# Tightening the landing wait between groups of four gathers in the attention stream of a GNN kernel

## The chip, the core and the metric

The kernel runs on one core of a Trainium2 chip. The metric is the device time of one execution in microseconds. The kernel before takes 6764.24 us, the median of three runs that lie between 6754.37 and 6793.64 us.

The core's engines are named as in the profile: PE (matmuls; PEld is its weight load), DVE (vector), ACT (scalar), POOL (GpSimd) and SP (which here only issues plain DMAs). POOL issues the indirect DMAs, the gathers.

## What is computed

Four graph layers run one after the other over 6250 nodes with 128 features and 100000 edges sorted by destination, each followed by a layer norm: a transformer convolution done twice (with 4 heads), an MLP over summed edge features, a relation attention with 16 edge types, and a weighted RGCN done twice. The change touches the transformer convolution:

```
def _transformer_conv(x, src, dst, ea, Wq, bq, Wk, bk, Wv, bv, We, Ws, bs, H, C):
    q = (x @ Wq + bq).reshape(n, H, C)
    k = (x @ Wk + bk).reshape(n, H, C)
    v = (x @ Wv + bv).reshape(n, H, C)
    e = (ea @ We).reshape(-1, H, C)
    kj = k[src] + e
    vj = v[src] + e
    alpha = einsum('ehc,ehc->eh', q[dst], kj) / sqrt(C)
    p = exp(alpha - segment_max(alpha, dst)[dst])
    w = p / segment_sum(p, dst)[dst]
    out = segment_sum(vj * w, dst)
    return out + x @ Ws + bs
```

`k[src]` and `v[src]` are the gathers: for each edge, one row of 256 float32 numbers (v and k side by side) is fetched from a table in HBM.

## The kernel before

The edges lie in 784 tiles of 128. The function `conv_stream` runs once for each of the two convolutions ("layer 1" and "layer 2" below). Inside it five engines run programs of their own, tied by semaphores.

**The gather (POOL, lines 853 to 898).** One indirect DMA fetches one tile: 128 rows of 1 KB, 128 KB in all, into one of 28 places of a ring in SBUF (`RING = 14` pairs of tiles). The DMAs are issued in groups of four. `borders` holds the 14 ends of the groups of a round of 56 tiles: 4, 8, ..., 56. The first DMAs of each group (the heads) count up the semaphore `landed`; the last `LATE` of each group (the tails) count up one of two semaphores `last_landed`, taken in turn by even and odd groups. `LATE` is 2. Ahead of the first DMA of a group POOL waits in this order: until ACT has taken the last tile that lay in these places of the ring (`taken`, line 871), until the tails of the group before last have landed (line 874), and until the heads of the group just issued have landed (line 880). Right behind the first DMA of the new group it counts up `pairs_in` (lines 887 to 890), by which ACT learns how many pairs of tiles are there. `pairs_by` is that number for each group: (end - LATE) // 2.

**The consumers.** The edges are worked through in 44 chunks of 10 pairs (a pair that spans two windows of 128 destination nodes stands twice, so a chunk takes 8.9 new pairs on average). For each chunk ACT copies the ten pairs out of the ring (lines 980 and 981, "the take"); ahead of every second pair it waits for `pairs_in` (line 978). DVE multiplies the keys with the queries that PE has selected by a one-hot matmul (lines 1110 and 1042), sums, and runs a segmented maximum that goes through PE transposes; ACT takes the exponential; DVE weights the values; PE sums them into windows (line 1028, and line 1025 for the edge features that only layer 1 has), and DVE adds the sums to the accumulator (line 1093). The matmul steps of a chunk run during the next chunk. The next take waits until the steps of the chunk that used its buffer are done (line 975).

**Other gathers.** Two later stages gather in groups of four as well, with a rule of their own, not touched: the relation scores (line 1892) and the RGCN (line 2259). There one semaphore counts the first three of each group and the group after it waits for all three.

The order of the work is the order in which the code is written; no planner is involved.

Of the kernel before, what the change touches and what calls it, by code (L numbers as in the profile page):

```python
# [72 lines left out]
def wait_for_step(engine, register, sig, n):  # L73

    engine.reg_alu(register, sig.at(n), 0, ALU.max)
    engine.wait_ge(sig.sem, register)


def gnn_program(nc, a, out):
# [5 lines left out]
    def signal(name):  # L85
        if name not in signals:
            signals[name] = Signal(ctx.enter_context(nc.semaphore(name)), 1 if name in FROM_ONE else HEAD_STARTS.get(name, 0))
        return signals[name]
# [6 lines left out]
    def own_register(engine, name):  # L95
        used[name] = used.get(name, 0) + 1
        return engine.alloc_register(f"{name}_{used[name]}")
# [33 lines left out]
    with ctx:  # L131
# [618 lines left out]
        def conv_stream(qsplit, acc, x_t, layer, with_edges):  # L750
# [4 lines left out]
            with done:  # L755
# [42 lines left out]
                landed, last_landed = signal("cs_landed"), (signal("cs_last_landed0"), signal("cs_last_landed1"))  # L798
                OF_ROUND = 4 * RING
                borders = list(accumulate(2 * STREAM_GROUPS))  # L800
                LATE = 2
                HEADS_C, TAILS_C = OF_ROUND - LATE * len(borders), LATE * len(borders)
                pairs_by = [(end - LATE) // 2 for end in borders]
                ring3 = ring[:, :].rearrange("p (t c) -> p t c", c=KVW)
                ring_of = lambda place, lo: ring[:, bass.ds(place * (2 * KVW), 2 * KVW)].rearrange("p (j c) -> p j c", j=2)[:, :, lo:lo + D]
                key3 = key[:, :].rearrange("p (s c) -> p s c", s=CB)
# [45 lines left out]
                with nc.Block() as block:  # L852
                    @block.gpsimd
                    def _(pool):
                        released = own_register(pool, "released")

                        def once(i, again):
                            for turn, end in enumerate(borders):
                                first = borders[turn - 1] if turn else 0
                                lap, at = 2 * i + first // (2 * RING), first % (2 * RING)  # L860
                                follows = again or turn > 0
                                if at == 0:
                                    pool.tensor_copy(idx[:, first:first + 2 * RING], idx_all[:, bass.ds(lap * (2 * RING), 2 * RING)])\
                                        .then_inc(idx_ready.sem, 1)
                                    reuses = again or first > 0
                                    if reuses:
                                        _, lasts = nc.values_load_multi_w_load_instructions(
                                            last_of[0:1, bass.ds((lap - 1) * RING, RING)], engines=(mybir.EngineType.Pool,),
                                            min_val=0, max_val=NCH * CP - 1, skip_runtime_bounds_check_because=IN_RANGE)
                                if reuses:  # L870
                                    wait_for_step(pool, released, taken, lasts[(at + end - first - 1) // 2] + 1)
                                    pool.sem_inc(issuing.sem, 1)
                                if again or turn > 1:
                                    pool.wait_ge(last_landed[turn % 2].sem, last_landed[turn % 2].at(i * (8 * TAILS_C) + 16 * LATE * (turn // 2)))
                                    pool.sem_inc(issuing.sem, 1)
                                if at == 0:
                                    pool.wait_ge(idx_ready.sem, idx_ready.at(lap + 1))
                                    pool.sem_inc(issuing.sem, 1)
                                if follows:
                                    pool.wait_ge(landed.sem, landed.at(i * (16 * HEADS_C) + 16 * (first - LATE * turn)))  # L880
                                    pool.sem_inc(issuing.sem, 1)
                                for s in range(first, end):
                                    pool.indirect_dma_start(  # L883
                                        ring3[:, s % (2 * RING), :], None, kv_table,
                                        bass.IndirectOffsetOnAxis(ap=idx[:, s:s + 1], axis=0))\
                                        .then_inc((last_landed[turn % 2] if s >= end - LATE else landed).sem, 16)
                                    if s == first and follows:
                                        ahead = pairs_by[turn - 2] if turn > 1 else pairs_by[turn - 2] - OF_ROUND // 2 if again else 0
                                        known = pairs_by[turn - 1] if turn else pairs_by[-1] - OF_ROUND // 2
                                        pool.sem_inc(pairs_in.sem, known - ahead)  # L890
                        pool.wait_ge(idx_in.sem, idx_in.at(16))
                        once(0, False)
                        with pool.Fori(1, ROUNDS) as i:
                            once(i, True)
                        pool.wait_ge(landed.sem, landed.at(ROUNDS * (16 * HEADS_C)))
                        for sig in last_landed:
                            pool.sem_inc(issuing.sem, 1)
                            pool.wait_ge(sig.sem, sig.at(ROUNDS * (8 * TAILS_C)))
                        pool.sem_inc(pairs_in.sem, OF_ROUND // 2 - pairs_by[-2])
# [1382 lines left out]
        with ExitStack() as conv:  # L2282
            qsplit = sb(conv, "qsplit", [P, NW * 3 * QW], BF16)
            with ExitStack() as inner:
                acc = sb(inner, "acc", [P, NW * (ACCW + D)])
                opening(acc)
                conv_stream(qsplit, acc, acc[:, 0:NW * P], 1, True)
                x = sb(ctx, "x", [P, NW * D], side="right")
                finish_and_keys(acc, ACCW + D, x)
            with ExitStack() as inner:  # L2290
                acc = sb(inner, "acc", [P, NW * ACCW])
                conv_stream(qsplit, acc, x, 2, False)
                y = sb(inner, "y", [P, NW * D])
                conv_finish(acc, ACCW, y, 2, True, [(y[:, :], skip_rows), (x[:, :], a["x"])])
                layer_norm(x, y)
# [111 lines left out]
```

## Time and profile before

| what | value |
|---|---|
| median of three runs | 6764.24 us |
| the profiled execution's own time | 6770.94 us |
| span of the profiled execution | 6769.2 us |
| layer 1, from the take of its third chunk to that of its 43rd | 246.17 to 1403.02 us |
| layer 2, the same stretch | 1670.15 to 2713.61 us |
| gathers of both layers | 1568, of which 784 in each |

Times within the span are counted from its start. In the rows below "idle before" is the time an engine's datapath stood empty ahead of an instruction, with what ended it; "issue" means that nothing the profile shows was waited for. A POOL row of a gather is the time in which POOL makes the descriptors; the data land later.

### The profile page before, as it was taken

The numbers are of one execution on the slowest core, as the hardware profiler recorded it, in microseconds if no ns is written. First come the engines' busy times: TensorE is split into PE (matmuls) and PEld (weight loads), VectorE is DVE, ScalarE is ACT, GpSimd is POOL, SyncE is SP. The second block draws the span as 40 slices with busy tenths as digits, with TensorE's granted clock in tenths as the row PEclk, the third lists the DMA queues.
The fourth block names the chain that finished last, engine by engine and source line by source line (L and its number), as shares of the span: only waits on it lengthen the run. The fifth ranks groups of instructions, "written<-read, shape, count | busy, mean of one in ns | idle before, by whom it ended". The sixth has DMA issues, their size and how long they took to land. (4 is left out here: it accounts for less than half of the span.)

```text
span 6769.2 us, 101647 instructions
## 1 busy us (share of the span) xinstructions
PE 3427.5 (51%) x20392; PEld 2727.9 (40%) x20393; DVE 3648.0 (54%) x8382; ACT 2124.7 (31%) x5725; POOL 3639.4 (54%) x3951
## 2 busy tenths in 40 slices
PE   6677677776666666356777323423333343323322
PEld 3566666654555555234333112323222232222222
DVE  5666666666666666577777797223323222222223
ACT  2455555533555556333444256100000020000001
POOL 2556656624666666114666232466666636666664
PEclk7777877777666666577898655766556575566665
DMA  5455555544434344112211000211111121111111
GB/s 182 134 152 152 156 152 157 156 128 125 122 119 123 116 124 122 66 38 57 60 60 60 11 0 27 87 42 45 44 45 44 44 100 43 45 44 44 45 44 50
DMA packets 371162, 569.85 MB, mean 84 GB/s; under 512 B 87174, under 2 KB 247588, under 8 KB 370468
## 3 DMA queue, kind: packets, MB, share of 16 engines
q0 software_dynamic: 140272, 311.94, 17.1%
q1 hardware_dynamic: 230708, 256.19, 11.7%
q14 instruction: 155, 1.27, 0.1%
q8 instruction: 27, 0.44, 0.0%
HBM read 508.98 MB, written 58.86 MB: 84 GB/s over the span
## 5 line engine op out<-in xcount | busy, mean ns | idle before, releaser
L883 POOL DMA_INDIRECT ring<-kv_table,idx x1568 | 1519.7, 969 | 931.7 <-issue 466.4
L2259 POOL DMA_INDIRECT rows_in<-rel_table,idx x1568 | 1486.7, 948 | 821.5 <-DMA rows_in<-rel_table,idx 431.8
L1442 PE MATMUL ps_s<-rows_in,onehot 128*128 x3520 | 719.3, 388 | 1656.1 <-SPq L2275 1413.8
L1442 PEld LDWEIGHTS ps_s<-rows_in,onehot 128*128 128x128 f32 x3520 | 670.6, 293 | 1704.8 <-issue 1703.0
L1469 DVE TENSOR_TENSOR acc<-acc,ps_s 128x128 f32 x880 | 250.7, 285 | 1460.0 <-PE ps_s L1442 1442.6
L1028 PE MATMUL ps_s<-pv,lent 128*128 128x136 f32 x3520 | 827.2, 388 | 108.8 <-DVE acc L1093 108.3
L1028 PEld LDWEIGHTS ps_s<-pv,lent 128*128 128x128 f32 x3520 | 712.4, 282 | 147.0 <-DVE acc L1093 135.1
L1451 DVE TENSOR_SCALAR onehot<-iota_row,dloc_e,ewn_e 128x128 f32<-128x128 f32 x1772 | 546.6, 357 | 218.2 <-issue 172.5
L1892 POOL DMA_INDIRECT from_src<-score_table,idx x432 | 424.4, 982 | 239.4 <-DMA from_src<-score_table,idx 117.5
L986 ACT ACTIVATE lent<-iota_row,dloc_e 128x128 f32<-128x128 f32 x1760 | 531.6, 387 | 64.5 <-DVEq L1203 64.5
L1110 DVE TENSOR_TENSOR key<-ps_q,key 128x528 f32<-128x528 f32 x440 | 306.8, 707 | 417.0 <-PE ps_q L1042 277.5
L1042 PE MATMUL ps_q<-qsplit,st 128*128 x5280 | 442.9, 239 | 152.9 <-issue 106.6
L1968 PE MATMUL ps_f<-s_split,at_lo 128*128 128x392 bf16 x2112 | 445.5, 368 | 131.5 <-DVE found L2025 126.2
L980 ACT COPY key<-ring 128x256 f32 x880 | 352.4, 400 | 472.9 <-PE ps_s L1028 407.4
L1042 PEld LDWEIGHTS ps_q<-qsplit,st 128*128 128x128 bf16 x5280 | 374.2, 106 | 223.6 <-issue 195.9
L1093 DVE TENSOR_TENSOR acc<-acc,ps_s 128x264 f32 (+1 forms) x880 | 314.0, 357 | 254.2 <-PE ps_s L1028 205.9
L1025 PE MATMUL ps_s<-eb,lent 128*128 128x128 f32 x1760 | 401.4, 368 | 90.0 <-DVE acc L1093 78.9
L2025 DVE SCALAR_TENSOR_TENSOR found<-number,pick,ps_f 128x784 f32<-128x784 f32 x352 | 356.4, 1030 | 147.8 <-PE ps_f L1968 107.4
L1939 ACT ACTIVATE spare<-found 128x784 f32<-128x784 f32 x352 | 301.6, 857 | 367.5 <-DVE found L2025 338.2
L525 ACT ACTIVATE xt<-ps_x 128x896 f32<-128x896 f32 x21 | 19.3, 917 | 1257.9 <-PE ps_x L559 1257.9
L1539 ACT ACTIVATE ln_sq<-acc,ln_mean 128x128 f32<-128x128 f32 x49 | 18.9, 386 | 1191.3 <-DVEq L1523 1191.3
L1025 PEld LDWEIGHTS ps_s<-eb,lent 128*128 128x128 f32 x1760 | 332.2, 264 | 127.0 <-DVE acc L1093 108.6
(357 smaller groups left out, 5004.1 us busy)
## 6 DMA issues: line engine op xcount, KB each, us to landing
dl_row<-dloc_slots SPq DMA_DIRECT2D x132, 640.0 KB, 3.9
eb<-in_edge_attr SPq DMA_DIRECT2D x440, 128.0 KB
ring<-kv_table,idx POOLq DMA_INDIRECT x1568
rows_in<-rel_table,idx POOLq DMA_INDIRECT x1568
flags<-flag_rows SPq DMA_DIRECT2D x88, 168.0 KB
rel_table<-y_out SPq DMA_DIRECT2D x14, 1024.0 KB, 4.3
lo_row<-lo_rows SPq DMA_DIRECT2D x44, 256.0 KB, 4.1
rel_table<-y_out SPq DMA_DIRECT2D x14, 768.0 KB, 3.5
```

The lines of the kernel that those rows point to most:

```text
L883: pool.indirect_dma_start(ring3[:, s % (2 * RING), :], None, kv_table, bass.IndirectOffsetOnAxis(ap=idx[:, s:s + 1], axis=0))\
L980: act_e.copy(key3[:, 2 * m:2 * m + 2, 0:D], ring_of(places[m], D))
L986: ins = act_e.activation(lent4[:, k, s, :], iota_row[:, :], ACT.Abs, scale=-1.0, bias=dloc_e[:, bass.ds(c * CB + s, 1)])
L1025: pe.matmul(to[:, ACCW:total], lent4[:, k, 2 * m + j, :], eb3[:, 2 * m + j, :], start=(j == 0), stop=(j == 1))
L1028: last_mm = pe.matmul(to[:, 0:ACCW], lent4[:, k, 2 * m + j, :], pv4[:, k, 2 * m + j, :], start=(j == 0), stop=(j == 1))
L1042: last_mm = pe.matmul(ps4[:, b, s, 0:QW], st3[:, q * 4 + s, :], q_of(ws[(q * 4 + s) // 2], part), start=(part == 0), stop=(part == 2))
L1442: last_mm = pe.matmul(to, one(n, j), ring_rows(places[m], j), start=(j == 0), stop=(j == 1))
L1451: last = dve.tensor_scalar(one(n, j), iota_row[:, :], dloc_e[:, cell], scale[:, cell], ALU.is_equal, ALU.mult)
L1892: pool.indirect_dma_start(from_src[:, s:s + 1], None, flat_scores, bass.IndirectOffsetOnAxis(ap=idx[:, s:s + 1], axis=0))\
L1968: last_mm = pe.matmul(ps_f[:, b * 1024 + half * 512:b * 1024 + half * 512 + COLS // 2], at_lo4[:, k, u, :], s_split[:, at:at + COLS // 2], ...
L2025: dve.scalar_tensor_tensor(found3[:, u % 4, :].rearrange("p (b c) -> p b c", b=2), numbers, pick[:, bass.ds(FETCHED + c * U + u, 1)], ps_f ...
L2259: pool.indirect_dma_start(rows3[:, t, :], None, table, bass.IndirectOffsetOnAxis(ap=idx[:, t:t + 1], axis=0))\
```

## The change

`LATE` is 1 now and is written out. So three of the four DMAs of a group count as heads and one as tail, and ahead of a group POOL waits until the first three of the group before it have landed, instead of the first two. The tail wait two groups back covers one DMA instead of two. `pairs_by` has the same values as before for these borders: (4 - 2) // 2 and (4 - 1) // 2 are both 1, (8 - 2) // 2 and (8 - 1) // 2 are both 3, and so on. So ACT is told the same numbers at the same places of the program. No instruction is added, removed or moved on any engine; only the numbers waited for, and the semaphore that the third DMA of a group counts up, are others.

```diff
-                LATE = 2
-                HEADS_C, TAILS_C = OF_ROUND - LATE * len(borders), LATE * len(borders)
-                pairs_by = [(end - LATE) // 2 for end in borders]
+                HEADS_C, TAILS_C = OF_ROUND - len(borders), len(borders)
+                pairs_by = [(end - 1) // 2 for end in borders]
...
-                                    pool.wait_ge(last_landed[turn % 2].sem, last_landed[turn % 2].at(i * (8 * TAILS_C) + 16 * LATE * (turn // 2)))
+                                    pool.wait_ge(last_landed[turn % 2].sem, last_landed[turn % 2].at(i * (8 * TAILS_C) + 16 * (turn // 2)))
...
-                                    pool.wait_ge(landed.sem, landed.at(i * (16 * HEADS_C) + 16 * (first - LATE * turn)))
+                                    pool.wait_ge(landed.sem, landed.at(i * (16 * HEADS_C) + 16 * (first - turn)))
...
-                                        .then_inc((last_landed[turn % 2] if s >= end - LATE else landed).sem, 16)
+                                        .then_inc((last_landed[turn % 2] if s == end - 1 else landed).sem, 16)
```

## Rows read from the trace of the kernel before

**Rows 1.** The page: span, busy times, the costliest groups, two DMA issues.

```profile
span 6769.2 us, 101647 instructions
...
L883 POOL DMA_INDIRECT ring<-kv_table,idx x1568 | 1519.7, 969 | 931.7 <-issue 466.4
L2259 POOL DMA_INDIRECT rows_in<-rel_table,idx x1568 | 1486.7, 948 | 821.5 <-DMA rows_in<-rel_table,idx 431.8
...
dl_row<-dloc_slots SPq DMA_DIRECT2D x132, 640.0 KB, 3.9
```

**Rows 2.** Busy time by stretch: layer 1, layer 2, RGCN (us, busy, clock, DMA).

```profile
246.00:1403.00 1157.00, 836.15 (x5927) 746.17 (x5927) 745.27 (x1561) 618.50 (x1800) 694.73 (x738) 0.78 0.52 155
1670.00:2714.00 1044.00, 677.57 (x4326) 565.83 (x4327) 693.92 (x1562) 618.84 (x1802) 692.57 (x737) 0.66 0.41 121
4350.00:5400.00 1050.00, 324.45 (x1580) 301.76 (x1579) 312.16 (x1188) 0.00 (x0) 675.72 (x747) 0.60 0.18 44
```

**Rows 3.** Timeline of ACT: first copy of four takes (start, us, idle before).

```profile
246.17 0.41 ACT L980 COPY key<-ring 128x256 f32 x1 [6.84 <-PE ps_s L1028]
...
1403.02 0.41 ACT L980 COPY key<-ring 128x256 f32 x1 [6.77 <-PE ps_s L1028]
...
1670.15 0.41 ACT L980 COPY key<-ring 128x256 f32 x1 [4.36 <-PE ps_s L1028]
...
2713.61 0.41 ACT L980 COPY key<-ring 128x256 f32 x1 [4.38 <-PE ps_s L1028]
```

**Rows 4.** Timeline of POOL in layer 2, borders of groups of four.

```profile
2044.63 0.95 POOL L883 DMA_INDIRECT ring<-kv_table,idx  x1 [0.30 <-issue]
2045.88 0.95 POOL L883 DMA_INDIRECT ring<-kv_table,idx  x1 [0.30 <-issue]
...
2068.75 0.94 POOL L883 DMA_INDIRECT ring<-kv_table,idx  x1 [2.22 <-issue]
...
2091.16 0.94 POOL L883 DMA_INDIRECT ring<-kv_table,idx  x1 [2.51 <-DMA ring<-kv_table,idx]
```

**Rows 5.** Waits of POOL, layer 2, 1670 to 2714 (total, times, longest).

```profile
POOL ring L883 <- issue: 212.0, 630, 2.3
POOL ring L883 <- ACT pv L981: 96.6, 48, 7.1
POOL ring L883 <- DMA ring<-kv_table,idx: 32.9, 24, 2.5
POOL ring L883 <- POOL idx L863: 9.4, 10, 0.9
```

**Rows 6.** Waits of POOL, layer 1, 246 to 1403.

```profile
POOL ring L883 <- ACT pv L981: 215.9, 47, 11.1
POOL ring L883 <- issue: 214.6, 637, 2.2
POOL ring L883 <- DMA ring<-kv_table,idx: 20.6, 18, 1.8
POOL ring L883 <- POOL idx L863: 10.5, 11, 1.0
```

**Rows 7.** Timeline of POOL in the RGCN, one border.

```profile
5001.83 0.94 POOL L2259 DMA_INDIRECT rows_in<-rel_table,idx  x1 [1.10 <-DMA rows_in<-rel_table,idx]
```

**Rows 8.** Waits of POOL, RGCN (4350 to 5400), then relation scores (3120 to 3740).

```profile
POOL rows_in L2259 <- DMA rows_in<-rel_table,idx: 193.2, 174, 1.9
...
POOL from_src L1892 <- DMA from_src<-score_table,idx: 106.9, 81, 3.5
```

**Rows 9.** Waits of ACT, 1640 to 2750, at the take.

```profile
ACT key L980 <- PE ps_s L1028: 181.5, 42, 4.6
```

**Rows 10.** Timeline at the head of the layers: a first take waits; the full ring.

```profile
154.71 0.40 ACT L980 COPY key<-ring 128x256 f32 x1 [4.50 <-POOLq L890]
...
219.51 0.95 POOL L883 DMA_INDIRECT ring<-kv_table,idx  x1 [30.46 <-ACT pv L981]
...
1647.24 0.95 POOL L883 DMA_INDIRECT ring<-kv_table,idx  x1 [26.44 <-ACT pv L981]
```

## The prediction

> **What bounds the kernel now.** I began with the costliest groups of the page: the gather of the changed code is POOL's largest group, 1568 instructions of 969 ns, with 931.7 us idle ahead of them [rows 1]. It lies in two stretches, one for each layer. What paces such a stretch is seen best at the takes, since each chunk has one. From the third chunk's take to the 43rd's are 40 chunks: 1156.85 us in layer 1, 28.92 us a chunk, and 1043.46 us in layer 2, 26.09 us a chunk [rows 3]. In layer 2 all 42 waits at a take end on PE's matmul steps [rows 9], as do the takes shown of layer 1 [rows 3]: today the data are there when ACT comes for them. So the loop through ACT, DVE and PE sets the period, and POOL follows.
>
> How closely it follows is in POOL's waits. In layer 2 its 1044 us are 692.6 us busy, 212.0 us in short gaps, 96.6 us waiting for ACT to free places of the ring, 32.9 us waiting for landings and 9.4 us behind the copy of the indices; this closes at 1043.5 [rows 2, 5]. Only the 96.6 us are room: 2.4 us a chunk. In layer 1 the same row has 215.9 us, 5.4 us a chunk [rows 6]. All other stages run without this code.
>
> **The change: what it costs POOL.** Nothing is issued more or less and ACT is told the same numbers of pairs. The one term is the gap at the border between two groups, 178 of which lie in each stretch (712 or 713 gathers, the sum of the counts in [rows 5, 6], divided by four).
>
> Today most borders show the gap that also stands inside a group, 0.30 us [rows 4]. From one start to the next are 1.25 us, as the two starts at 2044.63 and 2045.88 show. Call X the time from the end of a gather's POOL instruction to the start of the group that waited for its landing (the landing and POOL's restart in one). The wait is for the second of four now. Its end lies 2 x 1.25 = 2.50 us before the fourth's, so an unnoticed wait means X of at most 2.80 us, and a noticed one of gap g means X = g + 2.50. After the change the wait is for the third, which ends only 1.25 us before the fourth: the gap becomes X - 1.25. So a border that shows 0.30 us now shows at most 1.55, and one that waits for a landing now gets 1.25 us more.
>
> For the low end of X I looked for a place with the new rule. The RGCN gathers in fours, waits for the first three, and stands 1.10 us at a border [rows 7], 193.2 / 174 = 1.11 us on average, but with half the bytes per gather and DMA engines only 0.18 busy [rows 2, 8]. The relation scores have the same rule and stand 106.9 / 81 = 1.32 us on average [rows 8]. A quiet border is then between 1.11 and 1.55 us; I take 1.32, the nearest row that also has other traffic beside it. The noticed landings are dearer: 24 in layer 2 with 32.9 / 24 = 1.37 us [rows 5] become 2.62 us; 18 in layer 1 with 20.6 / 18 = 1.14 us [rows 6] become 2.39. Such late landings are no surprise in a stretch whose DMA engines are 0.41 to 0.52 busy [rows 2] and where each chunk also loads a 640 KB tile that takes 3.9 us to land [rows 1]. Those 24 stand among about 130 borders that did not wait for ACT (178 less 48), 18%; in layer 1 among 131, 14%. The shares are rough, as some rows named ACT lie inside a group. Mean gap: layer 2 0.18 x 2.62 + 0.82 x 1.32 = 1.55 us, layer 1 0.14 x 2.39 + 0.86 x 1.32 = 1.47 us.
>
> The rule of the Trainium skill, page "DMA: Bandwidth & Descriptors", section "Anatomy of one DMA — SWDGE (gpsimd) path", has an indirect DMA cost about 2.0 us plus its bytes over 436 GB/s. That makes a ring gather of 131072 bytes only 0.15 us slower than one of the RGCN, so a gap of 1.11 + 0.15 = 1.26 us at every border; with it alone, layer 2 below would come to 868.9 + 178 x 1.26 = 1093 us, 49 us longer. It has no term for the 640 KB loads beside it, and 2.51 us at a border [rows 4] is where trace and rule part, so I keep the rows.
>
> **What POOL then needs.** Layer 2: busy 692.6; 534 gaps inside groups x 0.305 (1.25 less a gather of 0.945) = 162.9; seven long gaps inside a group, one in about every second round of 56, like the 2.22 us at 2068.75 [rows 4], 7 x 1.92 = 13.4; and 178 x 1.55 = 275.9. The copies of the indices are in the busy time and their gaps count as borders. Sum 1144.8 us, against 1043.5 now: 101 us more than the loop of the other engines leaves. The 96.6 us of waits for ACT are used up first, inside this sum. From there the takes wait for POOL: POOL becomes the bound of layer 2, at 28.6 us a chunk. The ring is full at the head of the stretch (POOL had waited 26.44 us there [rows 10]), and a lead of about one group, 4 x 1.25 = 5 us, is spent before the first take is late; the last chunks, outside the stretch, add 2.5 us each, about as much. I let the two cancel: 101.
>
> Layer 1: 694.7 + 535 x 0.305 + 13.4 + 178 x 1.47 = 694.7 + 163.2 + 13.4 + 261.7 = 1133 us, against 1157. That fits, with 24 us of 1157 left, so the loop still bounds it. For single chunks that come late I put 2 us.
>
> The head of each layer costs nothing. While the ring first fills, ACT's first take waits for groups (4.50 us at 154.71) and each such wait grows by 1 us, but then POOL stands 30.46 us with a full ring, because the second take comes only after the query projection [rows 10]. At the end of each layer the last landing wait is for all DMAs in both versions: 0.
>
> If the cover of layer 1 went, at the 1.55 us of layer 2 it would need 694.7 + 163.2 + 13.4 + 275.9 = 1147 us, still covered; at the unknown's high end see the first rival.
>
> **Sum.** 101 + 2 = 103 us on the profiled execution's 6770.9 us: 6874 us. That execution lies 6.7 us above the median of the runs, so the median after is about 6867; I say 6868.
>
> **Rivals.**
> 1. Both layers become POOL-bound. If late landings fall on more borders than the waits of today show (a wait for the second hides every lateness up to 1.25 us that a wait for the third will feel), the mean gap may be 1.75. Layer 2 then needs 868.9 + 178 x 1.75 = 1180 us, +137, and layer 1 871.3 + 311.5 = 1183, +26: together 163, so 6927. For it: 0.52 of the DMA engines' time is taken in layer 1 [rows 2], and 3.5 us is the longest such wait in the scores [rows 8]. Against: only 18 borders of layer 1 wait for a landing now.
> 2. On the other side, not slower: landings as quick as in the RGCN. With at most one gather outstanding at the restart instead of two, each lands sooner and every border costs 1.11 us. Layer 2 then needs 868.9 + 197.6 = 1066.5 us, +23, less the ring's lead of 5: +18, so 6782, which is within 0.5%. It decides at a mean gap of (1043.5 - 868.9) / 178 = 0.98 us, below which POOL keeps its room. For it: the RGCN's rows are very even. Against: twice the bytes, and 2.51 us seen.
>    The Trainium skill ("DMA: Bandwidth & Descriptors", "Latency and other measured facts") says that a lighter HBM load makes the fixed cost of a DMA smaller, which is this rival's direction; no row of before shows how far it goes here.
> 3. The later arrival is hidden: DVE needs the last pairs of a take only after PE's selections, so a take may run late without moving the chunk. Then 0, 6764. Against: this hides one lateness, not a rate; POOL needs more than a chunk's time for a chunk's tiles.
> 4. Faster: fewer gathers in flight leave the DMA engines to the flags and edge loads. No engine waits visibly for these in layer 2; worth perhaps -10 us, never 34.
>
> **How the numbers follow.** 0.5% of the time, 34 us, is what a measurement of this kernel can tell from no change. Forecast 0.63 (its own range, for mean gaps of 1.35 to 1.7 in layer 2, is 6830 to 6895), rival 1 0.20, rival 2 0.10, rival 3 0.05, rival 4 0.02. The range reaches from 6800, above rival 2, to 6945, beyond rival 1. Faster 0.02; same, rivals 2 and 3 with what lies low in the forecast, 0.13; slower 0.85.
>
> **What would show it.** In the profile after: POOL's gaps at borders near 1.3 us, named as landings, about 178 of them in layer 2's stretch instead of 24, and hardly a wait for ACT there; takes in layer 2 with waits inside them released by POOL's queue, and 28 to 29 us a chunk; layer 1's chunk still at 28.9 with POOL's waits for ACT shrunk to some 20 to 40 us; every other stage as long as before. Wrong it would be if the borders measure under 1.1 us, if layer 1 also gets its waits inside takes, or if PE, standing more, is granted another clock than 0.66 in layer 2 and the loop's own period moves.

## The result, and the profile after

The changed kernel takes 6916.25 us (median of 8 runs, 6899.37 to 6930.95), the kernel before 6764.49 us in 8 runs beside them. The ratio is 1.0221, with a 95% interval of 1.0201 to 1.0241: 152 us slower by the medians. The forecast was 6868 us, 104 us slower, with a range of 6800 to 6945. The direction and the range held; the forecast had two thirds of the loss. The result lies in the range because that reached beyond the first rival; the range of the forecast itself ended at 6895 us.

The page of the changed kernel, to be read against [rows 1]:

```profile
span 6916.1 us, 101647 instructions
...
L882 POOL DMA_INDIRECT ring<-kv_table,idx x1568 | 1510.7, 963 | 1114.5 <-DMA ring<-kv_table,idx 662.8
...
L2258 POOL DMA_INDIRECT rows_in<-rel_table,idx x1568 | 1487.2, 949 | 820.5 <-DMA rows_in<-rel_table,idx 431.0
```

The line numbers are lower by one. The span is 146.9 us longer. The gathers themselves are no slower (963 ns against 969), but POOL now stands mainly on their landing: 662.8 us of its 1114.5 us of idle time. In the kernel before, waits for landings were the smallest of the three parts that the row names:

```profile
L883 POOL DMA_INDIRECT ring<-kv_table,idx x1568 | 1519.7, 969 | 931.7 <-issue 466.4 <-ACT pv L981 372.8 <-DMA ring<-kv_table,idx 68.2
```

The RGCN's gathers, not touched, stand as they stood.

First copy of the third chunk's and of the 43rd's take, timeline of ACT in each layer (start, duration, idle before), the answer to [rows 3]:

```profile
236.96 0.41 ACT L979 COPY key<-ring 128x256 f32 x1 [5.73 <-PE ps_s L1027]
...
1431.34 0.41 ACT L979 COPY key<-ring 128x256 f32 x1 [5.51 <-PE ps_s L1027]
...
1704.80 0.40 ACT L979 COPY key<-ring 128x256 f32 x1 [4.37 <-PE ps_s L1027]
...
2858.64 0.41 ACT L979 COPY key<-ring 128x256 f32 x1 [4.18 <-PE ps_s L1027]
```

Layer 1 takes 1194.4 us for its 40 chunks, where it took 1156.9: 37.5 us more. Layer 2 takes 1153.8 us where it took 1043.5: 110.4 us more. Together 147.9 us, the whole of the longer span. So two numbers are to be explained, one for each layer.

POOL's waits in these two stretches, layer 1 first (total, times, longest), the answer to [rows 6] and [rows 5]:

```profile
POOL ring L882 <- DMA ring<-kv_table,idx: 325.2, 169, 3.7
POOL ring L882 <- issue: 178.8, 519, 2.2
POOL ring L882 <- ACT pv L980: 9.0, 17, 2.2
...
POOL ring L882 <- DMA ring<-kv_table,idx: 280.7, 167, 4.2
POOL ring L882 <- issue: 180.0, 511, 2.3
POOL ring L882 <- ACT pv L980: 11.5, 27, 3.6
```

Nearly every border waits for a landing now, 169 and 167 times, where it was 18 and 24 times. POOL's waits for ACT, which were its room, are gone in both layers (215.9 to 9.0 us, 96.6 to 11.5 us). POOL is the bound of both.

ACT shows the other side. Its waits in layer 1, then in layer 2:

```profile
ACT key L979 <- PE ps_s L1027: 224.1, 40, 7.0
...
ACT key L979 <- POOLq L889: 79.0, 33, 5.6
...
ACT key L979 <- POOLq L889: 180.3, 59, 4.8
ACT key L979 <- PE ps_s L1027: 150.7, 35, 4.4
```

Line 889 is POOL's count of pairs. In the kernel before no take of layer 2's stretch waited for it [rows 9], and none of layer 1's, whose takes waited for PE alone:

```profile
ACT key L980 <- PE ps_s L1028: 214.8, 40, 6.9
```

Now takes stop for the pairs to come, 59 times in layer 2 and 33 times in layer 1. One such take in layer 2, timeline of ACT:

```profile
2099.71 0.40 ACT L979 COPY key<-ring 128x256 f32 x1 [4.36 <-POOLq L889]
...
2105.91 0.40 ACT L979 COPY key<-ring 128x256 f32 x1 [2.43 <-POOLq L889]
...
2111.94 0.40 ACT L979 COPY key<-ring 128x256 f32 x1 [4.70 <-POOLq L889]
```

The stops are 6.2 and 6.0 us apart, one group of POOL's.

How late a border is depends on what else moves. Timeline of POOL and of SP's queue in layer 2:

```profile
2122.72 0.68 SPq L907 DMA_DIRECT2D flags<-flag_rows  x1
...
2123.93 1.09 POOL L882 DMA_INDIRECT ring<-kv_table,idx  x1 [1.29 <-DMA ring<-kv_table,idx]
...
2126.59 0.35 SPq L903 DMA_DIRECT2D dl_row<-dloc_slots  x1
2127.82 0.95 POOL L882 DMA_INDIRECT ring<-kv_table,idx  x1 [0.30 <-issue]
2132.36 0.94 POOL L882 DMA_INDIRECT ring<-kv_table,idx  x1 [3.59 <-DMA ring<-kv_table,idx]
```

The border at 2123.93 is a quiet one with 1.29 us. SP then loads flags and the 640 KB of `dl_row`, and the next border costs 3.59 us. Sorting the borders by the DMA packets that SP's queue started from 0.5 us before to 1.8 us after the end of the third gather: 134 of 176 in layer 2 had none, and their mean gap is 1.36 us; 26 had over 400 KB, and theirs is 3.22 us. In layer 1 only 91 of 177 had none, again with 1.36 us. This sorting is a correlation; the experiments below take the loads away.

### The profile page after: what moved, and what is told of

Its sections match the earlier page's. It is cut to its first block and busy times, and to the rows that moved or that the text cites. A ratio compares the mean times of both kernels' runs of the same rounds, so it can differ in the third digit from the quotient of the medians.

```text
span 6916.1 us, 101647 instructions
## 1 busy us (share of the span) xinstructions
PE 3410.9 (49%) x20392; PEld 2720.9 (39%) x20393; DVE 3647.2 (53%) x8382; ACT 2132.6 (31%) x5725; POOL 3629.9 (52%) x3951
## 5 line engine op out<-in xcount | busy, mean ns | idle before, releaser
L882 POOL DMA_INDIRECT ring<-kv_table,idx x1568 | 1510.7, 963 | 1114.5 <-DMA ring<-kv_table,idx 662.8
```

What stands on the lines that cost most here:

```text
L882: pool.indirect_dma_start(ring3[:, s % (2 * RING), :], None, kv_table, bass.IndirectOffsetOnAxis(ap=idx[:, s:s + 1], axis=0))\
```

## The experiments

The theory (A): the only price is POOL's gap at the borders. A quiet border costs about 1.35 us instead of 0.3, whichever the layer, and what stands above that is due to the loads that SP starts beside the gathers. Rivals: layer 1's loss comes from somewhere else (B); the third landing is late by itself, because gathers queue behind each other (C); the quiet gap belongs to the stage, not to the size of the gather (D).

The times of stretches below are from the third take to the 43rd, like those above. Ratios are against the kernel before, run beside each group of experiments (medians 6758.73, 6756.01 and 6751.24 us).

**Each layer alone.**

```diff
-                LATE = 2
+                LATE = 1 if layer == 1 else 2
```

> LATE is 1 in layer 1 alone, 2 in layer 2. Theory A (the loss is POOL's added border gap, each layer on its own): layer 1 takes some 37 us more, as its 40 chunks went from 1156.9 to 1194.4 us in the changed kernel, and layer 2 stays at 1043 us, so the kernel lies 30 to 42 us above before. Theory B (what layer 1 lost comes from elsewhere, the clock or the run, and only layer 2 pays for the rule): 0 to 5 us above before.

6817.24 us, ratio 1.0073 (1.0044 to 1.0101). Layer 1's stretch is 1194.4 us, layer 2's 1051.0 us.

```diff
-                LATE = 2
+                LATE = 2 if layer == 1 else 1
```

> LATE is 1 in layer 2 alone. Theory A: 105 to 115 us above before, all of it in layer 2 (1043 to about 1154 us for 40 chunks), and together with the run of layer 1 alone it gives the whole 150 us. Theory B: 145 to 150 us above before.

6877.5 us, ratio 1.0190 (1.0168 to 1.0213). Layer 1's stretch is 1157.0 us, layer 2's 1157.7 us.

POOL's waits for landings, the run of layer 1 alone first (its layers 1 and 2), then that of layer 2 alone (the same):

```profile
POOL ring L883 <- DMA ring<-kv_table,idx: 327.8, 169, 4.0
...
POOL ring L883 <- DMA ring<-kv_table,idx: 34.4, 26, 2.3
```

```profile
POOL ring L883 <- DMA ring<-kv_table,idx: 30.3, 21, 3.4
...
POOL ring L883 <- DMA ring<-kv_table,idx: 282.6, 165, 4.2
```

Each layer pays when its own wait is the tighter one, and keeps its old time otherwise. The stretches are within 8 us of what was expected (layer 2 of the first run, 1051.0 us, is the farthest off). The timed medians are 58 and 119 us above before, both more than I had written (30 to 42 and 105 to 115); by their intervals the two losses are 30 to 68 and 114 to 144 us. They add up to 2.6%, against 2.2% for both at once, which their intervals allow. B falls: layer 1's loss is real and its own.

**Without the edge loads of layer 1.** SP issues no load of edge features after the first chunk and counts their semaphore up itself.

```diff
+                                if not first:
+                                    sp.sem_inc(e_in[half].sem, 16 * HALF)
-                                for m in range(half * HALF, (half + 1) * HALF):
+                                for m in range(half * HALF, (half + 1) * HALF) if first else ():
                                     sp.dma_start(eb3[...], a["edge_attr"][...]).then_inc(e_in[half].sem, 16)
```

> The changed kernel, but the edge features of layer 1 are loaded for the first chunk only; the loads of the other 43 chunks (10 x 128 KB each) are left out and their semaphore is counted up by SP instead. Theory A (landings get late where SP's loads share the DMA engines): the mean border gap of layer 1 falls from 1.95 us to that of layer 2, 1.7, and the kernel takes 30 to 40 us less than the changed one (about 6880). Theory C (the third landing is as late without other traffic, because the gathers queue behind each other): the mean gap stays at 1.9 to 2.0 us and the time at 6905 to 6920.

6866.47 us, ratio 1.0175 (1.0152 to 1.0198), 50 us under the changed kernel by the medians, where 30 to 40 were expected. POOL's waits for landings in layer 1, and ACT's waits for POOL there:

```profile
POOL ring L882 <- DMA ring<-kv_table,idx: 278.1, 169, 3.9
...
ACT key L981 <- POOLq L889: 44.2, 16, 4.7
```

> The same loads left out of the kernel before. Both theories: no take waits for data there, so the time stays within 5 us of before (6760 to 6770). If the edge loads hold up layer 1 in some other way, this run shows by how much and is what the other run without them is to be compared with.

6743.87 us, ratio 0.9988 (0.9974 to 1.0001): no change, though its median lies 15 us under that of before, where I had allowed 5.

The 325.2 us of landing waits in layer 1 fell to 278.1, what layer 2 has (280.7), and the layer takes 1150.5 us, as the kernel before without these loads does (1148.3). The difference between the two layers is the edge loads. With them gone, layer 1's 1.65 us per landing wait make POOL about as long as the loop: takes still stop for it 16 times and POOL has only 9.2 us of waits for ACT, but the stretch is just 2 us longer.

**A smaller load of destination numbers.**

```diff
-                            sp.dma_start(dl_row[:, :], dloc_slots[0, bass.ds(c * (CB * P), CB * P)].partition_broadcast(P))\
+                            lo = 0 if isinstance(c, int) and c < 2 else (CB - 2) * P
+                            sp.dma_start(dl_row[:, lo:], dloc_slots[0, bass.ds(c * (CB * P) + lo, CB * P - lo)].partition_broadcast(P))\
```

> The changed kernel, but from the third chunk on the load of destination numbers (dl_row) brings 64 KB instead of 640 KB; the rest of it is left out. Theory A (late landings come from SP's loads that share the DMA engines): in layer 2, where this is the one large load, the share of borders over 1.6 us falls from 26% to under 12%, the mean gap from 1.73 to about 1.4 us, and the 40 chunks from 1154 to some 1095 us; the time is 60 to 90 us under the changed kernel's. Theory C (the gathers delay each other): the mean gap stays at 1.7 us and the time within 15 us of 6916.

6846.9 us, ratio 1.0130 (1.0101 to 1.0159), 69 us under the changed kernel by the medians. Layer 2's stretch is 1118.8 us. POOL's landing waits there:

```profile
POOL ring L882 <- DMA ring<-kv_table,idx: 247.4, 168, 3.1
```

So C falls: one of SP's loads cut, 35 us of layer 2 are back. But the details miss. I expected 1095 us and under 12% of the borders over 1.6 us; it is 1118.8 us and 43 of 176, 24%. As many borders are disturbed as before, by the flags and the remaining 64 KB, only less each: 2.10 us on average at the 36 borders with 50 to 200 KB beside them. The run shows that these loads make the landings late, not where the two meet: in the DMA engines, in HBM or elsewhere.

**None of SP's loads.** Besides the edge loads, those of `dl_row` and of the flags are left out from the third chunk on, with their semaphores counted up.

```diff
                         def fetch_dl(c):
+                            if not (isinstance(c, int) and c < 2):
+                                sp.sem_inc(dl_in.sem, 16)
+                                return
...
                         def fetch_flags(c):
+                            if not (isinstance(c, int) and c < 2):
+                                sp.sem_inc(fl_in.sem, 16 * N_FLAGS)
+                                return
```

> The changed kernel with none of SP's loads beside the gathers: edge features after the first chunk, destination numbers and flags after the second are left out, and SP counts their semaphores up. Theory A in full (a quiet border costs 1.35 us, everything above comes from SP's loads): the mean gap is 1.36 us in both layers and hardly a border stands over 1.6 us. Layer 2 falls from 1154 to 1154 - 176 x 0.37 = 1089 us, still over the 1043 us of before, and layer 1 to the 1148 us of the loop. The kernel is at 6800 to 6815. If a share of late landings stays, the gathers or the compute engines cause it, and layer 2 stays over 1100.

6805.01 us, ratio 1.0068 (1.0047 to 1.0090).

> The same loads left out of the kernel before, as the baseline of the other run: no landing waits at borders, POOL waits for ACT only, and both layers within 10 us of the kernel before, as the loop of ACT, DVE and PE sets them.

6745.26 us, ratio 0.9989 (0.9974 to 1.0004). Its stretches are 1145.8 and 1031.9 us, the second 12 us under before, a little more than allowed.

POOL's waits in layer 2 of the changed kernel without the loads:

```profile
POOL ring L882 <- DMA ring<-kv_table,idx: 215.9, 166, 1.9
POOL ring L882 <- issue: 179.6, 512, 2.3
POOL ring L882 <- ACT pv L988: 10.8, 27, 1.7
```

A border waits 215.9 / 166 = 1.30 us on average; counted with the few at which the copy of the indices stands between, the mean gap is 1.35 us, and 10 of 176 are over 1.6 us. Layer 2 takes 1090.2 us, where 1089 was expected. That splits layer 2's loss of 110 us: 47 us are paid by quiet borders (1043.5 to 1090.2) and 64 us by SP's loads (1090.2 to 1153.8). But layer 2 of the kernel before is 12 us shorter without the loads too, by one profiled run of each. Against that control the quiet borders cost 58 us (1031.9 to 1090.2), so 47 is the low end of their share. Layer 1 takes 1158.6 us there. I had expected 1148. It isn't POOL that holds it: POOL has 105.2 us of waits for ACT again, and no take waits for POOL. PE's granted clock is 0.77 in this stretch and 0.79 in the run without loads of the kernel before, and PE is busy for 845.0 us against 828.7 with the same matmuls, which is enough for the 13 us; what lowered the clock wasn't pursued.

**Fewer borders.**

```diff
-STREAM_GROUPS = (4, 4, 4, 4, 4, 4, 4)
+STREAM_GROUPS = (8, 8, 8, 4)
```

> The changed kernel with groups of 8, 8, 8 and 4 gathers in each 28 instead of seven groups of 4, so that 102 borders stand in a stretch of 40 chunks instead of 178. Theory A (the price is paid per border, 1.7 us instead of 0.3): layer 2 needs about 869 + 76 x 0.305 + 102 x 1.72 = 1067 us, some 24 us over before, layer 1 fits again; the kernel is 15 to 45 us above before, more if places of the ring freed eight at a time make POOL wait for ACT. If the loss were tied to how few gathers are in flight on average and not to borders, it would still fall, by less than half.

6776.1 us, ratio 1.0037 (1.0019 to 1.0056) instead of the changed kernel's 1.0221. Layer 2's stretch is 1062.8 us for the expected 1067, layer 1's 1159.0. POOL's waits in layer 2:

```profile
POOL ring L882 <- issue: 207.5, 607, 2.2
POOL ring L882 <- DMA ring<-kv_table,idx: 128.6, 80, 3.7
POOL ring L882 <- ACT pv L980: 35.7, 26, 5.6
```

A landing wait still costs 128.6 / 80 = 1.61 us; there are half as many. The price is paid by the border.

**A looser wait.** One pair less is then known to ACT at each border.

```diff
-                LATE = 2
+                LATE = 3
...
-                                        pool.sem_inc(pairs_in.sem, known - ahead)
+                                        if known > ahead:
+                                            pool.sem_inc(pairs_in.sem, known - ahead)
```

> The kernel before with LATE = 3: POOL waits only for the first of the four, and ACT is told one pair less at each border. Theory A (with LATE = 2 the gaps are already hidden, and POOL has room): no border waits for a landing, POOL waits longer for ACT, and the time is that of before within 5 us. If the 33 us of landing waits in layer 2 of before still cost something, it is up to 10 us faster; if one pair less known to ACT matters, takes show waits for POOL and it is 10 us or more slower.

6752.06 us, ratio 0.9997 (0.9983 to 1.0012): no change. POOL's waits in layer 2:

```profile
POOL ring L883 <- ACT pv L982: 121.7, 46, 7.1
...
POOL ring L883 <- DMA ring<-kv_table,idx: 2.1, 7, 0.3
```

The 32.9 us of landing waits of [rows 5] went to 2.1, and the waits for ACT grew from 96.6 to 121.7. What POOL gains above the loop's pace it only waits away. No version found here beats the kernel before.

**Half the bytes in each gather.** The table is read as rows of 512 bytes, and ACT copies what came twice, as keys and as values. The indices are not doubled, so these rows are not the keys of the nodes: they come from the first half of the table. So the run changes the bytes of a gather and the part of HBM that it reads.

```diff
+                kv_halves = kv_table.rearrange("n (k c) -> (n k) c", k=2)
...
-                                        ring3[:, s % (2 * RING), :], None, kv_table,
+                                        ring3[:, s % (2 * RING), 0:D], None, kv_halves,
...
-                                act_e.copy(key3[:, 2 * m:2 * m + 2, 0:D], ring_of(places[m], D))
+                                act_e.copy(key3[:, 2 * m:2 * m + 2, 0:D], ring_of(places[m], 0))
```

> The changed kernel, but each gather brings rows of 512 bytes instead of 1 KB (the values are left out; ACT copies the keys twice in their place). Theory A: the quiet border falls from the median of 1.34 us to the 1.13 us of the RGCN, whose gathers have this size, the late ones stay late; the mean gap of layer 2 is about 1.5 us, and layer 2 is some 35 us shorter than in the changed kernel. Theory D (the quiet gap does not depend on the bytes but on the stage): the median stays at 1.3 us and the time within 10 us of the changed kernel's.

6821.32 us, ratio 1.0094 (1.0065 to 1.0123). The median gap is 1.12 us in layer 2, down from 1.34, and the RGCN shows 1.11 on average [rows 8]; the late borders stay. Layer 2's stretch is 1109.9 us, 44 us shorter (I had said 35). D falls: in the same stage the quiet gap came down to that of the RGCN, by 0.22 us for 64 KB. That it is the bytes, and not the smaller part of the table, is likely but not shown.

## Why the prediction was right or wrong

**What bounds: right before the change, and after it for layer 2 alone.** The loop of ACT, DVE and PE paced both layers before, and POOL's room was what it waited for ACT. The looser wait, which gives POOL more and the kernel nothing, and the vanished waits for ACT after the change confirm it. After the change POOL bounds layer 2, as forecast, but layer 1 too, which was to stay with the loop. Waits inside the takes of layer 1 had been named as a sign of being wrong, and there are 33 waits for POOL at its takes. The other sign, PE's granted clock in layer 2, moved from 0.66 to 0.64; POOL's own time closes there, as the next sum shows.

**Numbers of borders and closure: right.** Layer 2 after: 680.7 us busy and 280.7 + 180.0 + 11.5 us of waits make 1152.9 of its 1153.8 us. Since POOL is now behind instead of ahead, fewer gathers fall into the stretch (704 and 176 borders, not 712 and 178): 11.9 us less busy, six gaps and two borders less, some 17 us off the 1144.8 of the sum.

**Price of a quiet border: right.** 1.32 us was taken from the relation scores, between bounds of 1.11 and 1.55. The medians are 1.34 in layer 2 and 1.32 with no loads beside.

**Mean gap: the step that failed.** It was put at 1.55 us for layer 2 and 1.47 for layer 1. The landing waits are 280.7 / 167 = 1.68 us and 325.2 / 169 = 1.92 us; over all borders, with the copies of the indices between, 1.73 and 1.95. In the changed kernel 46 of 176 borders (26%) and 88 of 177 (50%) stand over 1.6 us. I had taken the share of late ones from the borders at which the old wait was noticed, 18% and 14%, and had given the borders at which POOL waited for ACT (178 less 48) the same share. That is the error. The trace of before shows one such border, on the timelines of SP's queue and of POOL:

```profile
2058.79 0.35 SPq L904 DMA_DIRECT2D dl_row<-dloc_slots  x1
...
2060.03 0.95 POOL L883 DMA_INDIRECT ring<-kv_table,idx  x1 [0.30 <-issue]
2065.59 0.94 POOL L883 DMA_INDIRECT ring<-kv_table,idx  x1 [4.61 <-ACT pv L981]
```

The second gather of this group ended on POOL at 2058.48, and its last landing count came at 2061.88, 3.40 us later, where 1.83 is the median. A wait for the third would have stood about 2.9 us with such a landing (3.40, and 0.77 for POOL's restart, less 1.25). But POOL waited for ACT until 2065.59, and the row names ACT. In layer 2 of before the landing of the second gather can be read at 142 of the 178 borders. At 37 (26%) it is late enough for over 1.6 us under the new rule: 18 of these waited for a landing, and 19 are among the 22 that waited for ACT; none of the 89 quiet borders is so late. Reckoned from these landings in the same way, the mean gap is 1.74 us, where 1.73 was measured. So layer 2's gap could be read in the trace of before. Without SP's loads no landing of the kernel before is so late, at 304 readable borders of both layers; and where layer 2 keeps the old wait and layer 1 has the new one, it shows the same as before (21 of 24 that waited for ACT, mean gap 1.75). In layer 1 it is 47 of 152 (31%), 29 of them behind waits for ACT, and a mean gap of 1.73. Why it becomes 1.95 there isn't fully shown; without the edge loads it is 1.68.

The first rival put the mean gap at 1.75 in both layers, with a chance of 0.20. Its number was near, but not its reason: it had the lateness hidden in the slack of the old wait, where it was hidden behind the waits for ACT.

**The sum by layer.** Layer 2: 101 us forecast, 110 in the trace: about 26 us more for the dearer borders, 17 us less for the fewer gathers, so part of the error was cancelled by luck. Layer 1: 2 us forecast, 37.5 in the trace, because with 1.92 instead of 1.47 us its POOL needs 178 x 0.45 = 80 us more than the 1133 that I gave it, less the same 17, far over the 24 us that were left. This one term makes the 44 us by which the trace's 146.9 exceeds the 103 of the sum. Without the edge loads layer 1's landing waits are 278.1 / 169 = 1.65 us, and there POOL is about level with the loop, as the run shows (1150.5 us against 1148.3).

**Rivals.** The first came nearest with 6927 us: POOL bounds both layers. Its shares by layer were off (137 and 26 us, where 110 and 37.5 were measured). The second, landings as quick as in the RGCN, fell: with fewer gathers in flight the quiet gap is 1.34 us, not 1.11. The third, lateness hidden in the loop, fell by the 59 waits for POOL at takes and the 110 us of layer 2. The fourth left no trace.

**Weighing the rule.** By the fit of the Trainium skill ("DMA: Bandwidth & Descriptors", "Anatomy of one DMA — SWDGE (gpsimd) path") 64 KB more cost 0.15 us, and the prediction's estimate from it was 1.26 us for every border. The run with half the bytes measured 0.22 us, and a quiet border 1.34. The fit was thus near for quiet borders. That its sum of 49 us agrees with the 47 us that layer 2 loses without SP's loads is partly luck: the borders are dearer there (1.35 us on average), and the fewer gathers in the stretch take about as much off. The other 64 us are those of SP's loads, as the run without them shows.

**The head of the layers** was put at nothing. Outside the two stretches the spans differ by 146.9 - 147.9 = -1 us, but as a sum of parts that differ by more: up to layer 1's third take the changed kernel is 9 us shorter, between the stretches 6 us longer, and behind them 2 us longer. In the other runs the third take begins anywhere from 230 to 252 us. So a cost of a few us at the heads can be neither seen nor excluded.

## What to carry to other kernels

A profile names one releaser for each gap, so a wait that stands behind another one leaves no row. Before tightening a wait, count the late landings over all borders, those that waited for something else included, and ask whether that other wait will still be there after the change: here it hid half of layer 2's late landings and went away with POOL's room. An engine with room can lose it at once: multiply the added gap by how often it comes and hold it against the waits of that engine for its consumer. Where a wait has to be tight, make it rarer; groups of eight brought the loss from 2.2% to 0.4%.

## What the hardware showed that was not expected

- From the last landing count to the start of the gather that waited for it are 0.77 us, with almost no spread (0.773 to 0.784 us for nine in ten of the 346 borders of the changed kernel whose counts are all recorded). So over half of the 1.34 us of a quiet border is this restart.
- The third gather of a group, 128 KB, landed 1.83 us (median) after the end of its POOL instruction in the changed kernel, and 2.6 us or more after it at a quarter of the borders.
- A gather's landing is pushed back by plain loads on SP's queue: in layer 2 the borders with over 400 KB beside them stand 1.9 us longer than those with none, although the DMA engines are only 0.36 busy there, and without the loads only 10 of 176 borders stand over 1.6 us.
